# Audio tower with attention and FFN on one core: setup order, folded maximum, stores, and the second FFN product in two half-precision parts

**Profiler page.** One profiled execution on the slowest core, in us unless ns is written; L12 is line 12 of the kernel. 1 busy time (PEld: TensorE's weight loads), 2 busy tenths in 40 slices (PEclk: granted clock), 3 DMA queues, 4 the chain that ended last, 5 costly groups with the idle time before them and its releaser, 6 DMA issues.

```text
span 990.8 us, 14191 instructions
## 1 busy us (share of the span) xinstructions
PE 821.0 (83%) x5209; PEld 535.7 (54%) x5209; DVE 653.9 (66%) x1288; ACT 484.5 (49%) x772; POOL 381.6 (39%) x368
## 2 busy tenths in 40 slices
PE   5659959998889988899867655779799998999975
PEld 4535524544445444445323322659688787777853
DVE  4967748888888788887783784777674525435340
ACT  0347737777677756766452442234344333232221
POOL 1024427765667646784332432145253410000000
PEclk9559979999999999999997887899999779999997
DMA  5000000000000010000000000100000000000000
GB/s 118 0 1 1 1 1 1 1 1 1 1 1 1 2 23 1 1 1 2 0 1 12 25 1 0 31 1 2 1 1 1 1 5 1 13 12 24 2 23 24
DMA packets 8632, 8.33 MB, mean 8 GB/s; under 512 B 4950, under 2 KB 7181, under 8 KB 8565
## 3 DMA queue, kind: packets, MB, share of 16 engines
q1 hardware_dynamic: 5109, 6.51, 2.3%
q10 hardware_dynamic: 3456, 0.93, 0.6%
HBM read 5.04 MB, written 2.30 MB: 7 GB/s over the span
## 4 chain that ended last, share of the span: by engine, by line
PE 59%; DVE 19%; issue 9%; POOL 6%; ACT 5%; DMA 1%; ACTq 0%; POOLq 0%; DVEq 0%
PE p_y L736 26%; PE bank L1636 14%; PE bank L1654 6%; PE p_l L704 3%; ACT geluf L416 3%; PE bank L1742 3%; DVE ringA L568 2%; PE bank L1678 2%; DVE ringB L568 2%; POOL ringB L348 2%; POOL ringA L348 2%; DMA y<-in_L_tok_cw 1%; DVE y L509 1%; PE bank L1680 1%; DVE front L493 1%
## 5 line engine op out<-in xcount | busy, mean ns | idle before, releaser
L736 PE MATMUL p_y<-ringA,wT 128*128 128x500 f16 (+1 forms) x1095 | 254.7, 379 | 22.4 <-DVE ringA L568 22.4
L348 POOL CAST ringA<-geluf 128x1000 f16<-128x1000 f32 x117 | 151.2, 1294 | 115.6 <-ACT geluf L416 62.5
L736 PEld LDWEIGHTS p_y<-ringA,wT 128*128 128x128 f16 x1095 | 101.9, 98 | 134.8 <-DVE ringA L568 28.2
L438 ACT COPY y<-p_y 128x500 f32<-128x500 f32 (+1 forms) x204 | 110.7, 543 | 116.0 <-PE p_y L736 115.1
L736 PE MATMUL p_y<-ringB,wT 128*128 128x500 f16 (+1 forms) x621 | 141.1, 372 | 24.5 <-DVE ringB L568 22.5
L568 DVE TENSOR_TENSOR ringA<-geluf,ringA 128x1000 f16<-128x1000 f32 x117 | 148.1, 1267 | 18.8 <-POOL ringA L348 18.0
L416 ACT ACTIVATE geluf<-y,coef 128x1000 f32<-128x1000 f32 (+1 forms) x92 | 110.3, 1203 | 71.0 <-DVE ringA L568 31.2
L416 ACT ACTIVATE geluf<-p_l,coef 128x1000 f32<-128x1000 f32 x96 | 113.8, 1187 | 22.5 <-DVE ringA L568 16.6
L607 DVE BATCH_NORM_STATS2 bstA<-y 128x6 f32<-128x500 f32 (+2 forms) x124 | 80.4, 649 | 61.2 <-ACT y L438 59.4
L348 POOL CAST ringB<-geluf 128x1000 f16<-128x1000 f32 x63 | 87.6, 1390 | 67.5 <-ACT geluf L416 57.7
L736 PEld LDWEIGHTS p_y<-ringB,wT 128*128 128x128 f16 x621 | 57.6, 99 | 92.9 <-DVE ringB L568 31.8
(11 more groups left out here) (319 smaller groups left out, 1244.3 us busy)
## 6 DMA issues: line engine op xcount, KB each, us to landing
out<-fcn SPq DMA_DIRECT2D x4, 558.0 KB
y<-in_x SPq DMA_DIRECT2D x2, 844.4 KB
y<-in_L_tok_cw ACTq DMA_DIRECT2D x4, 192.0 KB, 7.7
fcn<-in_L_ffn_w_fc SPq DMA_DIRECT2D x1, 576.0 KB, 3.9
front<-in_L_ffn_w_proj SPq DMA_DIRECT2D x1, 384.0 KB, 3.5
front<-in_L_attn_W_qkv SPq DMA_DIRECT2D x1, 288.0 KB, 3.1
front<-in_L_ffn_w_proj SPq DMA_DIRECT2D x1, 192.0 KB, 5.1
y<-in_x SPq DMA_DIRECT2D x2, 90.5 KB
```

Source lines behind the costliest of these rows:

```text
L348: pool.tensor_copy(ring_rows(u, 0, 2, first_row(u)), split_ap(geluf, u)).then_inc(hi_done, 1)
L438: nc.scalar.copy(y_out(t), p_y[:, t.bank, 0:t.size]).then_inc(evac_done, 1)
L736: last = pe.matmul(o, lhs, rhs, start=(m == 0), stop=(m == len(ops) - 1))
```

**Timings so far.**

| | before |
|---|---|
| median of 3 runs | 990.58 us |
| profiled execution: time, span | 992.5 us, 990.8 us |
| busy TensorE, weight load, VectorE, ScalarE, GpSimd | 821.0, 535.7, 653.9, 484.5, 381.6 us |
| granted TensorE clock, mean | 0.92 |
| granted clock from 20 to 30, 30 to 70, 940 to 960, 960 to 980 us | 0.81, 0.50, 1.00, 0.83 |
| VectorE busy in the four 10 us from 20 to 60 us | 9.30, 9.93, 9.82, 9.28 us |
| TensorE, ScalarE busy from 900 to 920 us | 18.12, 5.55 us |
| first convolution product | at 69.13 us |

**Computes.**

```python
h = tok(x)        # six strided convolutions (128 channels), GroupNorm and gelu, then a projection to 192
# attention with random features, 12 heads, residual around it; then the FFN with mixed weights:
W0 = w_fc * C0            # 768 x 192
h = jnp.einsum('bte,he->bth', x, W0) + b0
h = new_gelu(h)           # tanh form
W1 = w_proj * C1          # 192 x 768
out = jnp.einsum('bth,eh->bte', h, W1) + b1
```

**Modification.**

1. Setup: the Gram products come before the input's chunks are turned; the window sums are made of pairwise adds; the high float16 parts of batches 1 to 3 are made by ScalarE, and the low parts of batches 2 and 3 move into layer 1 of batch 0.
2. The maximum over the folded weights goes across partitions by a transpose, a reduction and a product with ones, not by GpSimd; the mixing rows move behind the keys and queries.
3. The second FFN weight gets a scale and is split into two float16 parts side by side; gelu is applied twice to each hidden tile (float32, and float16 rounded), VectorE makes the low part from the two, and VectorE adds the two column halves of the output.
4. Stores go by halves of a batch, and for the last half by row tile.

```diff
+        act.wait_ge(up_made, 1)
+        for b in range(1, B):
+            nc.scalar.activation(x16[:, b, :, 0], xs[:, b, :], ACT.Identity, scale=up[0:P, 6 + b:7 + b]).then_inc(rest_high, 1)
...
-        split_x(0)
-        for b in range(B):
-            v.tensor_reduce(xsum[:, b, :], buf(y[2], P, [[1, CW], [CS, NCH]], off=b * XW), AX_X, ALU.add).then_inc(x_summed, 1)
+        def split_low(b):
+
+            v.wait_ge(rest_high, b)
+            link(v.scalar_tensor_tensor(out=x16[:, b, :, 1], in0=xs[:, b, :], scalar=up[0:P, 6 + b:7 + b], in1=x16[:, b, :, 0],
+                                        op0=ALU.mult, op1=ALU.subtract))
+
+        def split_double(b):
+
+            v.tensor_copy(x16[:, b, :, 2:4].bitcast(I32), x16[:, b, :, 0:2].bitcast(I32)).then_inc(rest_split, 1)
+
         v.wait_ge(g_done, 1)
         v.tensor_copy(gram[:, :, :], p_t[0:CW, 0:B * CW].rearrange("p (b s) -> p b s", b=B)).then_inc(g_kept, 1)
+        split_x(0)
+
+        half_x = SP // 2
+        sums = y[3][0:P, 0:B * half_x].rearrange("p (b s) -> p b s", b=B)
+        link(v.tensor_tensor(sums, xs[:, :, 0:half_x], xs[:, :, half_x:SP], ALU.add))
+        for n in (half_x // 2, half_x // 4, half_x // 8):
+            link(v.tensor_tensor(sums[:, :, 0:n], sums[:, :, 0:n], sums[:, :, n:2 * n], ALU.add))
...
         split_w(1)
         split_w(2)
-        for b in range(1, B):
-            split_x(b)
+        split_low(1)
+        split_double(1)
...
         for t in slots:
+            if t.layer == 1 and t.batch == 0 and not t.final and t.j in (3, 9):
+                split_low(2 + t.j // 9)
+            if t.layer == 1 and t.batch == 0 and not t.final and t.j in (6, 12):
+                split_double(2 + t.j // 12)
...
-        if c == FOLD + 12:
-            pool.wait_ge(folded_max, 1)
-            pool.partition_all_reduce(scales[:, 1:2], scales[:, 0:1], C, bass.bass_isa.ReduceOp.max).then_inc(folded_all, 1)
...
+        if c == FOLD + 11:
+            pe.wait_ge(folded_max, 1)
+            pe.transpose(bank[0:1, 2, 384:384 + C], scales[:, 0:1], ident[:, :]).then_inc(max_turned, 1)
+        if c == FOLD + 14:
+            pe.wait_ge(max_kept, 1)
+            pe.matmul(bank[:, 2, 352:353], ones[0:1, :], most[0:1, 0:1], start=True, stop=True).then_inc(folded_all, 1)
...
-        for i in range(3):
-            if c == FOLD + 6 + i:
-                mix_rows(v, i)
-        if c == FOLD + 9:
-            mix_sums(v)
...
+                if b == B - 1 and 1 <= r <= 3:
+                    mix_rows(v, r - 1)
+                if b == B - 1 and r == 4:
+                    mix_sums(v)
...
-                    S.activation(hid[:, t, :], bank[:, FORWARD[t % 2], 0:HALF], GELU, bias=bfc[:, t:t + 1], scale=unscale[:, 2 + t:3 + t]).then_inc(hidden_kept.sem, 1)
+                    hidden_low.wait(act, f, HT * half + t - 1)
+                    S.activation(hid[:, t % 2, :], bank[:, FORWARD[t % 2], 0:HALF], GELU, bias=bfc[:, t:t + 1], scale=unscale[:, 2 + t:3 + t]).then_inc(hidden_kept.sem, 1)
+                    S.activation(hidh[:, t, :], bank[:, FORWARD[t % 2], 0:HALF], GELU, bias=bfc[:, t:t + 1], scale=unscale[:, 2 + t:3 + t]).then_inc(hidden_high.sem, 1)
...
+        def w1_parts():
+
+            v.wait_ge(w1_spread, 1)
+            link(v, v.tensor_copy(scales[:, 2 + HT:3 + HT], bank[:, QX, C:C + 1]))
+            factors(v, 2 + HT, 3 + HT)
+            link(v, v.tensor_scalar(w1T[:, :, 0, :], w1f[:, :, :], up[:, 2 + HT:3 + HT], None, ALU.mult))
+            v.scalar_tensor_tensor(out=w1T[:, :, 1, :], in0=w1f[:, :, :], scalar=up[:, 2 + HT:3 + HT], in1=w1T[:, :, 0, :], op0=ALU.mult, op1=ALU.subtract).then_inc(w1_split, 1)
...
+                if what == "hidden":
+                    hidden_high.wait(v, f, HT * half + r + 1)
+                    v.tensor_tensor(hidl[:, r, :], hid[:, r % 2, :], hidh[:, r, :], ALU.subtract).then_inc(hidden_low.sem, 1)
...
-                    link(v, v.tensor_tensor(osb[:, r, :], bank[0:P, FORWARD[r % 3 % 2], 0:E], rows[:, 2, :], ALU.add))
+                    out_bank = FORWARD[r % 3 % 2]
+                    link(v, v.scalar_tensor_tensor(out=osb[:, r, :], in0=bank[0:P, out_bank, E:2 * E], scalar=unscale[0:P, 2 + HT:3 + HT], in1=rows[:, 2, :], op0=ALU.mult, op1=ALU.add))
+                    link(v, v.scalar_tensor_tensor(out=osb[:, r, :], in0=bank[0:P, out_bank, 0:E], scalar=unscale[0:P, 2 + HT:3 + HT], in1=osb[:, r, :], op0=ALU.mult, op1=ALU.add))
                     v.tensor_tensor(osb[:, r, :], osb[:, r, :], res[:, f, r, :], ALU.add).then_inc(ffn_out_done.sem, 1)
...
-                        hidden_kept.wait(pe, f, HT * half + n - 1)
+                        hidden_high.wait(pe, f, HT * half + n - 1)
...
-                        hidden_kept.wait(pe, f, HT * (half + 1))
+                        hidden_low.wait(pe, f, HT * (half + 1))
...
-                    mm(bank[0:P, FORWARD[n % 2], 0:E], [(hid[:, t, n * P:(n + 1) * P], w1T[:, t, :]) for t in range(HT)], ffn_out_mm)
+                    at_ = slice(n * P, (n + 1) * P)
+                    for t in range(HT):
+                        pe.matmul(bank[0:P, FORWARD[n % 2], 0:2 * E], hidh[:, t, at_], w1T[:, t, :, :].rearrange("p s e -> p (s e)"), start=(t == 0), stop=False, skip_group_check=True)
+                    for t in range(HT):
+                        last = pe.matmul(bank[0:P, FORWARD[n % 2], 0:E], hidl[:, t, at_], w1T[:, t, 0, :], start=False, stop=(t == HT - 1), skip_group_check=True)
+                    last.then_inc(ffn_out_mm.sem, 1)
...
         for b in range(B):
-            ffn_out_done.wait(sp, b, R)
...
+            ffn_out_done.wait(sp, b, 3)
+            store(b, 0, 0, 3, P)
+            if b == B - 1:
+                for r in range(3, R):
+                    ffn_out_done.wait(sp, b, r + 1)
+                    store(b, 1, r, r + 1, P - r // (R - 1))
```

More of the change, by code:

```diff
@@ L505, in split_w @@
                                    op0=ALU.mult, op1=ALU.subtract).then_inc(w_split, 1)
-        split_x(0)
-        for b in range(B):
-            v.tensor_reduce(xsum[:, b, :], buf(y[2], P, [[1, CW], [CS, NCH]], off=b * XW), AX_X, ALU.add).then_inc(x_summed, 1)
+        def split_low(b):
[4 more added lines that the diff above has]
+            v.tensor_copy(x16[:, b, :, 2:4].bitcast(I32), x16[:, b, :, 0:2].bitcast(I32)).then_inc(rest_split, 1)
         v.wait_ge(g_done, 1)
         v.tensor_copy(gram[:, :, :], p_t[0:CW, 0:B * CW].rearrange("p (b s) -> p b s", b=B)).then_inc(g_kept, 1)
+        split_x(0)
[4 more added lines that the diff above has]
+            link(v.tensor_tensor(sums[:, :, 0:n], sums[:, :, 0:n], sums[:, :, n:2 * n], ALU.add))
+        link(v.tensor_tensor(sums[:, :, 0:CS], sums[:, :, 0:CS], sums[:, :, CS:2 * CS], ALU.add))
+        link(v.tensor_tensor(xsum[:, :, 0:CS], sums[:, :, 0:CS], sums[:, :, 2 * CS:3 * CS], ALU.add))
+        link(v.tensor_tensor(xsum[:, :, CS:CW], xsum[:, :, 0:S0], xs[:, :, 0:S0], ALU.subtract))
+        v.tensor_tensor(xsum[:, :, CS:CW], xsum[:, :, CS:CW], xs[:, :, SP:XW], ALU.add).then_inc(x_summed, 1)
         split_w(1)
         split_w(2)
-        for b in range(1, B):
-            split_x(b)
+        split_low(1)
+        split_double(1)
         v.wait_ge(u_done, 1)
@@ L649, in turn_chunks @@
             last.then_inc(t_mm, 1)
+        pe.wait_ge(g_kept, 1)
+        pe.wait_ge(w_kept, 2)
+        for b in range(B):
+            for i in range(CH):
+                at = (b * CH + i) * CW
+                last = pe.matmul(p_y[:, 0, at:at + CW], w0T[:, i, :], gram[:, b, :], start=True, stop=True)
+        last.then_inc(u_done, 1)
         pe.wait_ge(x_split, 1)
@@ L662, in _ @@
         turn_first(1, NCH // 6)
[L664 to L671, removed]
+        pe.wait_ge(x_summed, 1)
         pe.matmul(p_y[:, 1, 0:B * CW], ones[0:P, :], xsum[:, :, :].rearrange("p b s -> p (b s)"), start=True, stop=True).then_inc(u_done, 1)
@@ L691, in _ @@
         pe.wait_ge(w_kept, 7)
-        pe.wait_ge(x_split, B)
         ones_a = [u for u in slots if u.layer == 1 and not u.final]
@@ L748, in _ @@
                 pe.wait_ge(t_kept, (t.batch + 1) * (NCH // 2) + t.j)
+                pe.wait_ge(rest_split, t.batch + 1)
                 turn_chunks(t.j, t.batch + 1, p_t)
@@ L823, in transformer @@
     res = res_row.rearrange("p (b r e) -> p b r e", b=B, r=R)
-    hx = in_y1(2 * R * P).bitcast(F16).rearrange("p (b s n) -> p b s n", b=2, s=2)
+    hx_row = in_y1(2 * R * P)
+    hx = hx_row.bitcast(F16).rearrange("p (b s n) -> p b s n", b=2, s=2)
     hn = in_y1(R * P)
     zt_row = in_y1(2 * R * C)[0:P, :]
-    vals_row = in_y1(2 * R * HEADS * VW)[0:P, :]
+    vals_all = in_y1(2 * R * HEADS * VW)
+    vals_row = vals_all[0:P, :]
+    w1f = vals_all[:, 0:HT * E].rearrange("p (t e) -> p t e", t=HT)
     vals = vals_row.rearrange("p (b r n) -> p b r n", b=2, r=R)
@@ L838, in transformer @@
     mask, most = in_small(2), in_small(4)
-    scales, pow2, up, unscale = [in_small(2 + HT) for _ in range(4)]
```

(88 more changed lines are left out.)

24 lines of the change are left out of this document (13 added, 11 removed).

**Outcome.** Change in run time: -1.7%.

The kernel after takes 974.21 us (median, 972.93 to 975.43), the kernel before on the same chip 990.19 us (989.14 to 993.07). The ratio is 0.9834 [0.9807, 0.9861]: 16 us faster. The profiled execution of after took 973.13 us, its span is 971.4 us, at a mean granted clock of 0.928.

The account below looks back on a forecast made before the run. It took the kernel as a chain of stages with different limits, VectorE in the setup and ScalarE in some FFN halves; -8 -4 -12 +17 +3 +2 -5 = -7 gave 983 us, range 970 to 995 us.

Parts of the forecast that it names:

- the term for the folding stretch: Folded maximum: VectorE's 3.4 us wait for the GpSimd reduction goes and the mixing rows leave; about 4 us gained, uncertain.
- The setup: Up to the first convolution: pairwise adds and moved splits free some 15 us of VectorE; counted as 8 us gained, surest term.
- TensorE's chunk turns: In the setup, behind the Gram products, they become the next limit once VectorE is freed, so only 8 us is counted.
- The second product with gelu twice: FFN: 12 us gained by shorter half-precision products, 17 us back through ScalarE's gelus, 2 us for preparing second-weight parts.
- The 1.5 us per half: Second FFN product: half a batch falls from 6.1 us to 4.6 us, eight times, 12 us gained.
- the price of a pair: FFN gelus: 1.46 us of ScalarE a tile against TensorE's 0.8; 3 us more in each of four halves with little attention work.
- The clock: FFN: TensorE idling behind the gelus can lower the granted clock; 3 us added.
- The store: End of the span: 9.4 us lie bare, 3 to 4 should remain; 5.5 us gained, less 0.5 for the added VectorE operation.

**Why the direction was right and the size wrong.**

The prediction said 983 us (range 970 to 995), a gain of 7 us; measured were 974.21 us against 990.19, a gain of 16.

**The main cause is the maximum over the folded weights, taken off GpSimd, with the new slots of the folding around it** (slots are the places between the tower's convolutions). The kernel before with this one part alone took 974.65 us against 994.35 us, a ratio of 0.9823 [0.9773, 0.9874]; the whole change has 0.9834 [0.9807, 0.9861]. The parts beside it nearly cancel: by the traces the setup gives 10.2 us and the store 6.6, the second product takes 13.4. The mixing rows, moved from the folding stretch into the last batch's keys and queries, give about 6 us in the folding stretch, and most of that is lost again in keys and queries: with the rows alone put back into the kernel after, its ratio was the same, 0.9834 [0.9796, 0.9872].

That the direction came out so clearly is luck by the prediction's own terms. Put its 4 us for the folding stretch beside what the other parts measured (10.2 and 6.6 us gained, 5.4 and 13.4 lost), and the change gains 2 us.

**The step that failed is the term for the folding stretch.** The prediction priced maximum and mixing rows together at 4 us, from a list of waits that names GpSimd's reduction as the releaser once, for 3.4 us. Measured, after gains 21.4 us there. The list shows who waited for the instruction's result (VectorE 3.42 us; behind it ScalarE 4.23, and TensorE idle for 5.04). It doesn't show what the instruction did to its own engine: in the trace before, GpSimd stood idle for 5.87 us ahead of a reduction of 0.38 us, and for another 6.69 us ahead of the first power behind it, with nothing in the profile that held it up ("issue"). The second gap is the worse one, because that power is the rsqrt of a GroupNorm in the tower: from 520 to 525 us TensorE, VectorE and ScalarE did nothing, and from 525 to 535 us TensorE ran at a granted clock of 0.50, the lower of its two levels (1.2 of 2.4 GHz). With the maximum over TensorE the same power waits 0.51 us, for VectorE, and TensorE keeps the granted clock of 1.00 there.

The first gap is described in the Trainium skill, page "GPSIMD Engine Reference", section "2.1 Instruction dispatch": the first call of a freshly loaded kernel pays about 6 us more for loading code, with no instruction in the profile that shows it. The trace agrees: 5.87 us before, and 5.95 us where the reduction was put back unread. The second gap, 6.69 and 6.74 us, follows a reconfiguration of GpSimd as well, but the section doesn't say that going back costs again; it is read here from the two traces, and it is absent in every kernel without the reduction.

How the cost divides is settled only in part. A reduction that nobody reads, put back into the kernel after, brought back both gaps, and came 9.3 us later to a memset of GpSimd that closes the folding stretch, and 6.4 us later to the end of the span. The maximum alone, in the kernel before, was worth 15.2 us at that memset and 19.3 us at the end. The second gap costs 6.2 us in either comparison, and the stretch around the first 3.3 us without and 4.2 us with a wait for the result. What is left is therefore hardly that wait: 4.2 us lie behind the second gap and some 4 us just behind the memset, where the kernel before has folding and convolution products at half clock (5.31 and 3.93 us, where the kernel with the maximum alone takes 2.90 and 2.10). With the unread reduction the folding stood in its new slots, and the half clock cost 0.1 us there. How much of these 8 us the reduction causes, and how much the old slots, is open: in every run the new slots went along with the maximum on TensorE.

**The setup** was called 8 us; it measured 11.2 us at the first convolution products and 9.7 us behind layer 1 of batch 0. The first half of the reason holds: the sums shrank from 10.33 us to 2.15 + 2.29 us and 0.8 us of smaller adds. The next limit was not TensorE's chunk turns alone: the prediction gave ScalarE one high part, the code gives it three, and their 6.78 us stand on the critical chain ahead of the turns. The two deferred splits came onto the chain too, 2.3 us each, and cost 1 to 1.5 us.

**The second product with gelu twice** was called a loss of 7 us (12 gained on TensorE, 17 lost on ScalarE, 2 for the parts of the weight), or 10 with the clock. It lost 13.4 us. With the old second product in the kernel after, it took 963.68 us, a ratio of 0.9656 [0.9591, 0.9722]: without this part the change would have been about twice as good. Three terms were off, in opposite directions:
- The products did get shorter, from 6.1 to about 4.8 us for half a batch, but the three output tiles that they end in gained only about 0.8 us. VectorE now needs three operations for a tile instead of two, 1.20 us instead of 0.72, because the two column halves lie apart, and TensorE waits 0.28 us for a bank. The 1.5 us per half that the prediction booked were off the critical path by almost half.
- The gelus cost less than was said. The prediction took 1.46 us as the price of a pair, from a row of before that joins the gelus of two tiles and the wait for TensorE between them. In the trace after, the two gelus of a tile start 0.55 us apart and overlap, so a tile costs ScalarE about 1.1 us. In the first half of the last batch, which isn't interleaved, the time from the first hidden product to the first output product grew from 6.56 to 8.94 us, 2.4 us and not 3; 2.26 us of the 8.94 are TensorE's wait for the last low parts.
- The start was dearer: in the first batch, TensorE stood idle for 4.31 us ahead of its first output product, because VectorE was still splitting the second weight (1.42 us for its last operation) and making the low parts. By the third output tile of the first batch 5.9 us were lost, nearly half of the total.

Of the first batch's wait, this is the timeline of after; the split of the weight ends at 809.15, and the first output products start at 811.54, mostly at half clock:

```profile
807.73 1.42 DVE L1442 SCALAR_TENSOR_TENSOR w1T<-y,small,w1T 128x1152 f16<-128x1152 f32 x1
...
811.54 2.15 PE L1813 MATMUL bank<-w1T,shared 128*125 128x384 f16 x6 [4.31 <-DVE y L1510]
...
926.07 1.19 PE L1813 MATMUL bank<-w1T,shared 128*125 128x384 f16 x6 [0.28 <-DVE fcn L1519]
```

The same six products take 2.15 us there and 1.19 us at full clock in the last batch.

**The clock** was called 3 us, for a TensorE that idles in the FFN. It did fall there: from the first gelu to the last output operation the mean granted clock is 0.96 before and with the old second product, and 0.92 in the kernel after. What this costs is part of the 13.4 us; no run separates it.

A loss that the prediction didn't name stands in keys and queries, from the last convolution to the first gelu, where the mixing rows now lie: 5.4 us, from 203.1 to 208.5. TensorE had a granted clock of 0.50 from 675 to 680 us:

```profile
675.00:680.00 5.00, 4.31 (x21) 3.27 (x20) 0.15 (x1) 1.64 (x4) 0.62 (x1) 0.50 0.01 3
```

The kernel before did the work of that place with the clock at 1.00:

```profile
705.00:710.00 5.00, 3.85 (x32) 3.07 (x31) 1.43 (x3) 2.00 (x4) 1.16 (x1) 1.00 0.00 0
```

But the clock does not explain the loss: the kernel before had its half clock later in the same part (0.50 from 785 to 800 us), and the means over the part are 0.93 before and 0.92 after. In all three kernels with the rows moved, this part took 206.6 to 210.3 us up to the first gelu; in all three with the rows in their old place 203.0 to 204.1. Up to the first attention output alone, where nothing else of the change lies, it is 167.5 to 171.1 us against 165.1 to 165.2. So the loss goes with the move of the rows, which puts some 4.5 us more work on VectorE (131.5 us busy with the old second product, 127.0 before). By which wait they cost the time was not tried.

**The store** was called 5.5 us and gave 6.6: from the last output operation to the end it takes 3.2 us instead of 9.8.

**What to carry to other kernels.**

Price an instruction by what it does to its own engine as well as by who waits for its result: look for idle time of that engine ahead of the instruction and ahead of the next one behind it, above all where the releaser is "issue" and other engines depend on that engine soon. A 0.38 us reduction on GpSimd, put back with no one waiting for it, cost this kernel 6 to 9 us; the same maximum by a transpose, a reduction and a product with ones, with the slots that went with it, gained 15 to 19. Look also at what TensorE does right behind such a pause: where it came back at half clock, the cost depended on whether its products were what the rest waited for. Shorter products on TensorE can earn little where the engine behind them is given more operations per tile: sum the whole path of a tile, through the parts that another engine must make first and the operations that empty its bank.

**What was not expected of the hardware.**

- Going back from the reduction costs GpSimd as much as going to it: 5.87 and 5.95 us ahead of the reduction, 6.69 and 6.74 us ahead of the next power of a tile, with four reconfigurations counted on the power's line where the kernels without the reduction have two.
- Two gelus in a row on 128 x 375 elements start 0.55 us apart, though each is shown as 0.66 us: 0.11 us of one lies under the next. The Trainium skill, page "ScalarE: Activation LUTs", section "What ACT_TABLE_LOAD costs", says that back-to-back activations overlap by about 0.09 us; the trace agrees within 0.02 us.
- Keys and queries ran at half clock for some microseconds in the kernel after (0.50 from 675 to 680 us), where the kernel before had 1.00 throughout the same work. TensorE had just been working with gaps, 7.23 us of the 10 from 661.9 to 671.9 us, still at 1.00; but the kernel before had such a stretch too, 7.17 us of the 10 from 693.5 to 703.5 us, and its clock stayed up. 0.50 and 1.00 are the two levels that the Trainium skill names on its page "TensorE: Matmul & The Clock Gate", Part 1 (1.2 and 2.4 GHz). What decided between them here is open, and over the whole part the two kernels have nearly the same mean, 0.92 and 0.93.
